# Layer norms normalized on GpSimd instead of VectorE in a one-block language-model tower

## The chip, the cores and the metric

The kernel runs on one core of a Trainium2 chip. The metric is the device time of one execution in microseconds. Five engines work side by side, each through its own instruction list: TensorE (PE; its weight loads are PEld), VectorE (DVE), ScalarE (ACT), GpSimd (POOL) and SyncE (SP, which only issues transfers). They wait for each other with semaphores that the kernel sets and waits for by hand.

## The reference

Token ids `x` (16 sequences of 128) pick rows of a table with 128 columns. Then come one attention block and one mixture-of-experts block, each behind a layer norm without scale or shift:

```python
def _layernorm(x, axis=-1, eps=1e-05):
    m = jnp.mean(x, axis=axis, keepdims=True)
    v = jnp.var(x, axis=axis, keepdims=True)
    return (x - m) / jnp.sqrt(v + eps)

h = jnp.take(w, x, axis=0)                                     # 16 x 128 x 128
h = h + attn(_layernorm(h), Wq, Wk, Wv, log_lambda)            # softmax(-dist(Q, K)^2 / 2 lam^2) V
h = h + ffn(_layernorm(h), rw, rb, w1, b1, w2, b2)
# ffn: 8 experts, gelu(x w1[e] + b1[e]) w2[e] + b2[e], summed with leaf
# probabilities of a tree of 7 sigmoid nodes (x rw + rb)
```

## The kernel before

**Tiling.** The 16 sequences are 4 groups of 4; a group is 512 tokens. One sequence's rows are a tile of 128 partitions (tokens) by 128 columns of `h`. The attention of a group and its FFN are one step of a software pipeline: while the experts of group g run, the attention of group g+1 is threaded through them. Only group 0 has nothing to hide behind; it is done in two halves of two sequences (`HALVES`: `first` and `second`), so the start of the kernel is a chain of short steps.

**Experts.** A group's 8 experts with 512 hidden columns are 16 units (`U`; two per expert, 256 hidden columns each). For each unit TensorE does `up` (three matmuls for each 128 hidden columns: weights high times input high, weights low times input high, weights high times input low), ScalarE does the GELU (L493) and mostly the high part `g_hi` (L500; for some units VectorE does it, L674), VectorE makes the low part `g_lo = g_full - g_hi` (L676), and TensorE does `down` with high, low and mixed products (L935, L936, L940). VectorE's `mix` scales an expert's output with its leaf probability and GpSimd's `add` sums it up (L379). Each engine's list is written out by hand over `for g` (groups) and `for s` (16 steps).

**Weights.** The 16 weight tiles (128x512; `w1` and `w2` of each expert) are split into high parts (ScalarE, the last four VectorE, L701) and low parts (two on VectorE, 14 on GpSimd, `weights_low`, L372). The first five low parts GpSimd does between the steps of the start; tiles 5 to 15 are spread over the first steps of group 0, one or two a step.

**A layer norm** has these steps, with `k` 0 for attention and 1 for FFN and `c` a half or a whole group:

- `moments` on VectorE: statistics, mean and variance of each sequence, then variance plus epsilon (L582, L586, L589).
- `inverse_deviation` on GpSimd: power -0.5 over 128 x 2 or 128 x 4 numbers (L363).
- `normalize` on VectorE: one tensor_scalar for each sequence, subtract the mean and multiply by the inverse deviation, into `xn` (L595).
- `norm_turn` on TensorE: transposes of `xn` (L828), for projections or experts.

There are ten of them: two halves of two sequences and then three whole groups of four, for attention and for FFN. For a whole group the attention norm's power stands at step 15 of the group before the last, `normalize` at step 1 of the next (for group 1: in step 0 of group 0) and the transposes at step 2. For the FFN norm moments are at step 9, the power at step 10, `normalize` at step 11 and the transposes at step 12. At the start GpSimd waits three times for VectorE's `normalize` before it goes on with weight tiles (`pool.wait_ge(ln_done[...])`).

**Around it.** At a group's start VectorE makes the leaf probabilities (`leaves`: two small tensor_scalars for the sides, two products, L656 to L662), TensorE transposes them (`leaf_turn`, L879), and a transfer spreads them. In GpSimd's list the indirect gathers of the table's rows stand among all this (L356): the first four for group 0, then group 1's, and those of later groups at steps 10 to 12, for statistics at step 15.

Of the kernel before, what the change touches and what calls it, by code (L numbers as in the profile page):

```python
# [6 lines left out]
def bass_lm_tower_kernel(  # L7
# [24 lines left out]
    ALU = mybir.AluOpType  # L32
# [30 lines left out]
    with ctx:  # L63
# [22 lines left out]
        moment = [sb("moment_attn", [P, GB, 2]), sb("moment_ffn", [P, GB, 2])]  # L86
        veps = [sb("veps_attn", [P, GB]), sb("veps_ffn", [P, GB])]
        rstd = [sb("rstd_attn", [P, GB]), sb("rstd_ffn", [P, GB])]
        xn = sb("xn", [P, GB, D])
# [68 lines left out]
        ln_rstd = [sem("ln_rstd_attn"), sem("ln_rstd_ffn")]  # L158
        ln_done = [sem("ln_done_attn"), sem("ln_done_ffn")]
# [75 lines left out]
        def whole(n):  # L235
            return Chunk(n, 0, GB, n + len(HALVES), pa[0], pa[1], pa[1], pa[0], (pa[0], pa[1]), pa[1],
                         ((2 * n, 0, pa[0]), (2 * n + 1, 2, pa[0])))
# [17 lines left out]
        def row_of(c, b):  # L255
            return h[:, c.group * GB + b, :]
# [91 lines left out]
        def _(pool):  # L348
# [8 lines left out]
                    out=h[:, b, :], out_offset=None, in_=tok_w,  # L357
                    in_offset=bass.IndirectOffsetOnAxis(ap=ids_cols[:, b:b + 1], axis=0)).then_inc(done, 16)

            def inverse_deviation(k, c):  # L360
                pool.wait_ge(ln_var[k], c.turn)
                part_of = batch_rows(c)
                nc.gpsimd.tensor_tensor(rstd[k][:, part_of], veps[k][:, part_of], neg_half[:, part_of],  # L363
                                        ALU.pow).then_inc(ln_rstd[k], 1)

            def weights_low(ts):
                for t in ts:
# [15 lines left out]
            first, second = HALVES  # L383
            for c in HALVES:
                for b in range(c.b0, c.b0 + c.nb):
                    gather(b, gathered_seq[b])
            inverse_deviation(0, first)
            gather(GB, gathered_group[0])
            inverse_deviation(0, second)
            for b in range(GB + 1, 2 * GB):  # L390
                gather(b, gathered_group[0])

            pool.wait_ge(shift_ready, second.turn)
            weights_low((2,))
            inverse_deviation(1, first)
            pool.wait_ge(ln_done[1], first.turn)
            weights_low((3,))
            inverse_deviation(1, second)
            pool.wait_ge(ln_done[1], second.turn)
            weights_low((4,))  # L400
            inverse_deviation(0, whole(1))
            pool.wait_ge(ln_done[0], whole(1).turn)

            later_tiles = {0: (5,), 1: (6,), 2: (7,), 3: (8,), 4: (9,), 5: (10,), 6: (11,), 7: (12, 13), 8: (14,), 9: (15,)}
            gathers = {10: (0, 1), 11: (2,), 12: (3,)}
# [1 line left out]
            for g in range(G):  # L407
                n = g + 1
                for s in range(U):
                    if n < G and s == 10:  # L410
                        inverse_deviation(1, whole(n))
                    if n + 1 < G and s == 15:
                        inverse_deviation(0, whole(n + 1))
                    if s % 2 == 0 and s > 2:
                        add(g, s // 2 - 1)
                    if g == 0 and s in later_tiles:
                        weights_low(later_tiles[s])
                    if n + 1 < G and s in gathers:
                        for b in gathers[s]:
                            gather((n + 1) * GB + b, gathered_group[n])  # L420
                if n < G:
                    add(g, E - 1)
# [142 lines left out]
        def _(dve):  # L565
# [4 lines left out]
            for j in range(S // 32):  # L570
                last = dve.transpose(ids_cols[32 * j:32 * j + 32, :], ids_rows[:, 32 * j:32 * j + 32])
# [17 lines left out]
                dve.tensor_scalar(veps[k][:, batch_rows(c)], moment[k][:, batch_rows(c), 1], LN_EPS, None,  # L589
                                  ALU.add).then_inc(ln_var[k], 1)  # L590

            def normalize(k, c):
                dve.wait_ge(ln_rstd[k], c.turn)
                for b in range(c.b0, c.b0 + c.nb):
                    last = dve.tensor_scalar(xn[:, b, :], row_of(c, b), moment[k][:, b, 0:1], rstd[k][:, b:b + 1],  # L595
                                             ALU.subtract, ALU.mult)
                last.then_inc(ln_done[k], 1)

            def queries(c):
                dve.wait_ge(kq_done, c.turn)  # L600
                dve.tensor_copy(q_side[HD:P, tokens(c)], c.kq_bank[HD:P, 0:c.nb * S]).then_inc(q_ready, 1)
# [115 lines left out]

            first, second = HALVES
            moments(0, first)
            normalize(0, first)  # L720
            moments(0, second)
            weights_low(0)
            queries(first)
            normalize(0, second)
            query_norms(first)
            shifts(first)
            queries(second)
# [3 lines left out]
            attend(first)  # L731
            moments(1, first)
            probs_turned(second)
            normalize(1, first)
            attend(second)
            moments(1, second)
            input_low(first)
            normalize(1, second)
            weights_low(1)
            input_low(second)  # L740
            moments(0, whole(1))
# [7 lines left out]
            for g in range(G):  # L749
                n = g + 1  # L750
                for s in range(U):
# [12 lines left out]
                    if s % 2 == 0 and s > 2 and s != 10:  # L764
                        mix(g, s // 2 - 1)
                    if c:
                        if s == 1 and g > 0:
                            normalize(0, c)
                        if s == 4:
                            queries(c)  # L770
                        if s == 5:
                            query_norms(c)
                            shifts(c)
                        if s == 8:
                            probs_turned(c)
                        if s == 9:
                            attend(c)
                            moments(1, c)
                        if s == 11:
                            normalize(1, c)  # L780
                        if s == 13:
                            input_low(c)
                        if s == 15:
                            router_bias(n)
# [5 lines left out]
                        split(n, s + 2 - U)  # L790
                    if s == 9:
                        mix(g, 4)
                    if g == 0 and s == 0:
                        normalize(0, c)

            g, e = G - 1, E - 1
            dve.wait_ge(down_done, g * U + UPE * (e + 1))
# [271 lines left out]
```

## Time and profile before

| | |
|---|---|
| median of 3 runs | 234.43 us (234.55, 234.43, 233.76) |
| the profiled execution | 233.39 us, span in the trace 231.6 us |
| TensorE busy | 216.3 us, 93% of the span |
| VectorE busy | 173.5 us, 75% |
| ScalarE busy | 170.3 us, 74% |
| GpSimd busy | 92.6 us, 40% |
| mean granted TensorE clock | 0.998 |

All times of single instructions come from the one profiled execution and count from its span's start. A busy share is a mean over the whole span; the first 28 us, where the start's chain runs, look different from the rest.

### The profile page before, as it was taken

To read this page: it belongs to the slowest core of one execution; us is meant where nothing else is said; L and a number is where in the kernel's file an instruction comes from. 1 tells how busy PE (TensorE), PEld (TensorE's weight loads), DVE (VectorE), ACT (ScalarE), POOL (GpSimd) and SP (SyncE) were. 2 spreads that over 40 slices of the span, in tenths; PEclk is the share of its full clock that TensorE was granted. 3 is DMA by queue.
4 is the path that set the end of the run, shared out by engine and by line. 5 is a ranking of instruction groups with operands and counts; after the bars stand their busy time and mean duration, and the time that the engine had idled before them with its cause. 6 is when DMAs were issued, how large, how long until landed. Compare 5 with 4: busy or idle time off the path is not lost.

```text
span 231.6 us, 3008 instructions
## 1 busy us (share of the span) xinstructions
PE 216.3 (93%) x1017; PEld 172.4 (74%) x1017; DVE 173.5 (75%) x315; ACT 170.3 (74%) x255; POOL 92.6 (40%) x74
## 2 busy tenths in 40 slices
PE   0798899999999989999999989999999999999992
PEld 0676776788678867888778867888778888888881
DVE  3568689999796797666496797666497776888684
ACT  2278889779587678779687778779687788767950
POOL 4666509379898260213088250203052220222222
PEclk9999999999999999999999999999999999999999
DMA  2599018000001009300001009300000009300001
GB/s 36 139 332 342 1 62 304 0 3 0 0 3 31 14 3 287 122 4 0 0 1 34 14 3 287 121 3 0 0 0 0 4 8 291 113 0 3 0 0 45
DMA packets 11261, 15.11 MB, mean 65 GB/s; under 512 B 1311, under 2 KB 7918, under 8 KB 11246
## 3 DMA queue, kind: packets, MB, share of 16 engines
q1 hardware_dynamic: 10558, 13.87, 19.0%
q0 software_dynamic: 512, 1.05, 1.6%
q8 instruction: 8, 0.13, 0.2%
q14 instruction: 7, 0.06, 0.1%
q10 hardware_dynamic: 176, 0.01, 0.0%
HBM read 13.81 MB, written 1.11 MB: 64 GB/s over the span
## 4 chain that ended last, share of the span: by engine, by line
PE 76%; DVE 12%; ACT 4%; DMA 2%; issue 2%; POOL 2%; ACTq 0%; POOLq 0%
PE hid L895 11%; PE hid L900 11%; PE hid L896 11%; PE y L935 10%; PE y L936 10%; PE y L940 10%; PE y L930 4%; DVE g_lo L676 4%; ACT g_full L493 2%; DMA h<-in_L_tok_w_dram,ids_cols 1%; PE pa L853 1%; PE pa L844 1%; ACT g_hi L500 1%; PE pa L868 1%; PE pa L828 1%
## 5 line engine op out<-in xcount | busy, mean ns | idle before, releaser
L493 ACT ACTIVATE g_full<-hid,small_t 128x512 f32<-128x512 f32 x116 | 78.6, 688 | 31.5 <-PE hid L900 30.8
L676 DVE TENSOR_TENSOR g_lo<-g_full,g_hi 128x1024 fp32r<-128x1024 f32 x58 | 81.6, 1408 | 22.2 <-ACT g_hi L500 21.6
L379 POOL TENSOR_TENSOR acc<-acc,part 128x512 f32<-128x512 f32 x27 | 38.0, 1407 | 95.8 <-DVE part L686 95.7
L895 PE MATMUL hid<-x_hi,w_hi 128*128 128x512 f32 (+1 forms) x132 | 54.8, 416 | 0.8 <-ACT x_hi L473 0.8
L900 PE MATMUL hid<-x_lo,w_hi 128*128 128x512 f32 (+1 forms) x132 | 50.5, 387 | 0.0
L896 PE MATMUL hid<-x_hi,w_lo 128*128 128x512 f32 (+1 forms) x132 | 50.5, 383 | 0.0
L935 PE MATMUL y<-g_hi,w_hi 128*128 128x512 f32 x116 | 46.6, 402 | 0.2 <-DVE acc L686 0.2
L936 PE MATMUL y<-g_hi,w_lo 128*128 128x512 f32 x116 | 45.3, 390 | 0.0
L500 ACT ACTIVATE g_hi<-g_full 128x1024 fp32r<-128x1024 f32 x41 | 43.5, 1061 | 1.3
L940 PE MATMUL y<-g_lo,w_hi 128*128 128x512 f32 x116 | 35.9, 390 | 0.0
L895 PEld LDWEIGHTS hid<-x_hi,w_hi 128*128 128x128 f32 x132 | 24.9, 188 | 7.0 <-issue 2.0
L896 PEld LDWEIGHTS hid<-x_hi,w_lo 128*128 128x128 f32 x132 | 24.9, 188 | 5.6 <-issue 1.4
L900 PEld LDWEIGHTS hid<-x_lo,w_hi 128*128 128x128 f32 x132 | 24.6, 188 | 5.4 <-DVE x_lo L641 0.2
L372 POOL TENSOR_TENSOR w_lo<-w_raw,w_hi 128x512 fp32r<-128x512 f32 x14 | 22.2, 1606 | 10.0 <-DVE xn L595 8.6
L940 PEld LDWEIGHTS y<-g_lo,w_hi 128*128 128x128 f32 x116 | 21.7, 188 | 5.1 <-DVE g_lo L676 0.4
L935 PEld LDWEIGHTS y<-g_hi,w_hi 128*128 128x128 f32 x116 | 21.8, 188 | 4.8 <-issue 0.6
L936 PEld LDWEIGHTS y<-g_hi,w_lo 128*128 128x128 f32 x116 | 21.8, 188 | 4.1
L356 POOL DMA_INDIRECT h<-in_L_tok_w_dram,ids_cols x16 | 19.0, 1190 | 5.9 <-issue 3.1
L686 DVE SCALAR_TENSOR_TENSOR part<-y,small_t,leaf_bc 128x512 f32<-128x512 f32 x27 | 20.1, 744 | 1.7 <-PE y L940 1.7
L674 DVE CAST g_hi<-g_full 128x1024 fp32r<-128x1024 f32 x17 | 14.7, 862 | 2.5 <-ACT g_full L493 2.4
L363 POOL TENSOR_TENSOR rstd_ffn<-veps_ffn,neg_half 128x4 f32<-128x4 f32 (+1 forms) x5 | 7.2, 1440 | 14.3 <-DVE veps_ffn L589 14.3
L930 PE MATMUL y<-g_whole,w_raw 128*128 128x512 f32 x24 | 11.3, 592 | 0.0
(120 smaller groups left out, 205.3 us busy)
## 6 DMA issues: line engine op xcount, KB each, us to landing
leaf_bc<-leaf_scratch SPq DMA_DIRECT2D x16, 512.0 KB, 5.4
w_raw<-in_L_ffn_w_dram SPq DMA_DIRECT2D x16, 256.0 KB, 5.1
out_dram<-h SPq DMA_DIRECT2D x3, 256.0 KB, 6.2
h<-in_L_tok_w_dram,ids_cols POOLq DMA_INDIRECT x16, 3.4
out_dram<-h SPq DMA_DIRECT2D x2, 128.0 KB, 1.8
wv_rows<-in_L_attn_Wv_dram SPq DMA_DIRECT2D x1, 64.0 KB
leaf_scratch<-leaf_t SPq DMA_DIRECT2D x4, 16.0 KB, 1.4
wkq_rows<-in_L_attn_Wk_dram SPq DMA_DIRECT2D x1, 32.0 KB
```

The lines of the kernel that those rows point to most:

```text
L372: nc.gpsimd.tensor_tensor(lo_tile(t), raw_tile(t), hi_tile(t).bitcast(f32), ALU.subtract).then_inc(w_lo_pool, 1)
L379: nc.gpsimd.tensor_tensor(acc[:, :], acc[:, :], part[:, e % 2, :], ALU.add).then_inc(added, 1)
L493: last = nc.scalar.activation(to[:, t * N:(t + 1) * N], hid[u % 2][:, t * N:(t + 1) * N], ACT.Gelu, bias=b1_t(e, kp * UT + t))
L500: nc.scalar.activation(g_hi[:, u % HS, :], g_full[:, u % 2, :], ACT.Copy).then_inc(g_hi_act, 1)
L676: dve.tensor_tensor(g_lo[:, u % HS, :], g_full[:, u % 2, :], g_hi[:, u % HS, :].bitcast(f32), ALU.subtract).then_inc(g_lo_done, 1)
L895: mm(dst, w_hi, x_hi[:, toks], start=True, stop=False)
L896: mm(dst, w_lo, x_hi[:, toks], start=False, stop=False)
L900: return mm(dst, w_hi, x_lo[:, toks], start=False, stop=True)
L930: last = mm(dst, w2_raw[:, e, k, :], whole_g(u)[:, t * N:(t + 1) * N], start=k == 0, stop=k == KT - 1)
L935: mm(dst, w2_hi[:, e, k, :], g_hi[:, u % HS, t * N:(t + 1) * N], start=k == 0, stop=False)
L936: mm(dst, w2_lo[:, e, k, :], g_hi[:, u % HS, t * N:(t + 1) * N], start=False, stop=False)
L940: last = mm(dst, w2_hi[:, e, k, :], g_lo[:, u % HS, t * N:(t + 1) * N], start=False, stop=k == KT - 1)
```

## The change

The ten normalizations move from VectorE's list to GpSimd's, directly behind the power that they need. GpSimd waits for its own power's semaphore and then does two or four tensor_scalars with the same operands, and the last of them raises `ln_done`, for which TensorE waits as before. With that GpSimd's three waits for `ln_done` go. VectorE's calls of `normalize` go; no other call changes its place in a list.

```diff
-            def inverse_deviation(k, c):
+            def normalize(k, c):
                 pool.wait_ge(ln_var[k], c.turn)
                 part_of = batch_rows(c)
                 nc.gpsimd.tensor_tensor(rstd[k][:, part_of], veps[k][:, part_of], neg_half[:, part_of],
                                         ALU.pow).then_inc(ln_rstd[k], 1)
+                pool.wait_ge(ln_rstd[k], c.turn)
+                for b in range(c.b0, c.b0 + c.nb):
+                    last = nc.gpsimd.tensor_scalar(xn[:, b, :], row_of(c, b), moment[k][:, b, 0:1], rstd[k][:, b:b + 1],
+                                                   ALU.subtract, ALU.mult)
+                last.then_inc(ln_done[k], 1)
...
-            inverse_deviation(0, first)
+            normalize(0, first)
             gather(GB, gathered_group[0])
-            inverse_deviation(0, second)
+            normalize(0, second)
             for b in range(GB + 1, 2 * GB):
                 gather(b, gathered_group[0])

             pool.wait_ge(shift_ready, second.turn)
             weights_low((2,))
-            inverse_deviation(1, first)
-            pool.wait_ge(ln_done[1], first.turn)
+            normalize(1, first)
             weights_low((3,))
-            inverse_deviation(1, second)
-            pool.wait_ge(ln_done[1], second.turn)
+            normalize(1, second)
             weights_low((4,))
-            inverse_deviation(0, whole(1))
-            pool.wait_ge(ln_done[0], whole(1).turn)
+            normalize(0, whole(1))
...
                     if n < G and s == 10:
-                        inverse_deviation(1, whole(n))
+                        normalize(1, whole(n))
                     if n + 1 < G and s == 15:
-                        inverse_deviation(0, whole(n + 1))
+                        normalize(0, whole(n + 1))
...
-            def normalize(k, c):
-                dve.wait_ge(ln_rstd[k], c.turn)
-                for b in range(c.b0, c.b0 + c.nb):
-                    last = dve.tensor_scalar(xn[:, b, :], row_of(c, b), moment[k][:, b, 0:1], rstd[k][:, b:b + 1],
-                                             ALU.subtract, ALU.mult)
-                last.then_inc(ln_done[k], 1)
```

In VectorE's list these lines go: `normalize(0, first)` behind `moments(0, first)`; `normalize(0, second)` behind `queries(first)`; `normalize(1, first)` behind `probs_turned(second)`; `normalize(1, second)` behind `input_low(first)`; and in the steps `normalize(0, c)` at s = 1 (group 0: at the end of s = 0) and `normalize(1, c)` at s = 11.

## Rows read from the trace of the kernel before

**Rows 1.** Windows: stretch, its length, busy us (count) of PE, PEld, DVE, ACT, POOL; clock; DMA.
```profile
28.00:45.00 17.00, 16.57 (x72) 12.28 (x71) 15.74 (x21) 15.65 (x26) 6.40 (x5) 1.00 0.34 125
45.00:79.00 34.00, 34.00 (x160) 27.00 (x159) 28.75 (x45) 26.01 (x37) 27.28 (x18) 1.00 0.03 9
```

**Rows 2.** Chain that ended last, 8 to 48 us: start, length, what.
```profile
9.39 0.74 POOL rstd_attn L363
...
10.15 0.61 DVE xn L595 x2
...
13.37 0.69 PE pa L853 x4
...
21.11 1.28 POOL w_lo L372
...
22.83 0.71 POOL rstd_ffn L363
```

**Rows 3.** Timeline of GpSimd, first microseconds: start, length, instruction, [idle before <- releaser].
```profile
0.72 0.20 POOL L349 MEMSET ident<- 128x128 f32 x1 [0.29 <-POOLq L1056]
...
1.17 0.29 POOL L352 TENSOR_SCALAR_AFFINE_SELECT ident<-ident 128x128 f32<-128x128 f32 x1 [0.20 <-POOL neg_half L350]
```

**Rows 4.** Timelines of GpSimd and VectorE, where both work between SBUF tiles.
```profile
35.20 6.38 POOL L372 TENSOR_TENSOR w_lo<-w_raw,w_hi 128x512 fp32r<-128x512 f32 x4 [7.18 <-DVE xn L595]
...
35.45 2.13 DVE L676 TENSOR_TENSOR g_lo<-g_full,g_hi 128x1024 fp32r<-128x1024 f32 x1 [0.32 <-ACT g_hi L500]
...
84.55 2.21 POOL L379 TENSOR_TENSOR acc<-acc,part 128x512 f32<-128x512 f32 x1 [1.71 <-DVE part L686]
...
84.39 1.21 DVE L676 TENSOR_TENSOR g_lo<-g_full,g_hi 128x1024 fp32r<-128x1024 f32 x1
85.52 2.09 DVE L595 TENSOR_SCALAR xn<-h,moment_attn,rstd_attn 128x128 f32<-128x128 f32 x4
```

**Rows 5.** Timelines of GpSimd, VectorE, TensorE and ScalarE, group 0's first units.
```profile
27.02 1.01 POOL L363 TENSOR_TENSOR rstd_attn<-veps_attn,neg_half 128x4 f32<-128x4 f32 x1 [1.11 <-DVE veps_attn L589]
...
30.05 0.21 DVE L662 TENSOR_TENSOR leaf<-leaf,side 128x32 f32<-128x32 f32 x1
...
31.03 0.67 DVE L674 CAST g_hi<-g_full 128x1024 fp32r<-128x1024 f32 x1
31.74 2.36 DVE L676 TENSOR_TENSOR g_lo<-g_full,g_hi 128x1024 fp32r<-128x1024 f32 x2
34.01 1.11 DVE L595 TENSOR_SCALAR xn<-h,moment_attn,rstd_attn 128x128 f32<-128x128 f32 x4
...
30.51 0.27 PE L879 MATMUL pa<-ident,leaf 128*32 128x128 f32 x1
...
33.02 0.73 PE L940 MATMUL y<-g_lo,w_hi 128*128 128x512 f32 x2
...
33.06 1.27 ACT L493 ACTIVATE g_full<-hid,small_t 128x512 f32<-128x512 f32 x2 [0.45 <-DVE g_lo L676]
```

**Rows 6.** Timelines of GpSimd, VectorE and TensorE, start of group 1.
```profile
81.42 1.43 POOL L363 TENSOR_TENSOR rstd_attn<-veps_attn,neg_half 128x4 f32<-128x4 f32 x1 [2.82 <-DVE veps_attn L589]
...
81.97 1.23 DVE L676 TENSOR_TENSOR g_lo<-g_full,g_hi 128x1024 fp32r<-128x1024 f32 x1
...
83.89 0.28 PE L879 MATMUL pa<-ident,leaf 128*32 128x128 f32 x1 [0.74 <-DVE leaf L662]
```

**Rows 7.** Timelines of GpSimd, TensorE and VectorE, group 0's later steps; last, the page's DMA issues.
```profile
63.56 1.93 POOL L363 TENSOR_TENSOR rstd_ffn<-veps_ffn,neg_half 128x4 f32<-128x4 f32 x1 [0.65 <-DVE veps_ffn L589]
...
73.84 0.97 POOL L356 DMA_INDIRECT h<-in_L_tok_w_dram,ids_cols  x1
...
70.67 0.60 PE L828 MATMUL pa<-ident,xn 128*128 128x128 f32 x4
...
79.86 0.86 DVE L582 BATCH_NORM_STATS2 stats_attn<-h 128x6 f32<-128x128 f32 x4
...
h<-in_L_tok_w_dram,ids_cols POOLq DMA_INDIRECT x16, 3.4
```

More of the change, by code:

```diff
@@ L719, in _ @@
             moments(0, first)
-            normalize(0, first)
             moments(0, second)
@@ L723, in _ @@
             queries(first)
-            normalize(0, second)
             query_norms(first)
@@ L733, in _ @@
             probs_turned(second)
-            normalize(1, first)
             attend(second)
@@ L737, in _ @@
             input_low(first)
-            normalize(1, second)
             weights_low(1)
@@ L766, in _ @@
                     if c:
-                        if s == 1 and g > 0:
-                            normalize(0, c)
                         if s == 4:
@@ L778, in _ @@
                             moments(1, c)
-                        if s == 11:
-                            normalize(1, c)
                         if s == 13:
@@ L792, in _ @@
                         mix(g, 4)
-                    if g == 0 and s == 0:
-                        normalize(0, c)
             g, e = G - 1, E - 1
```

## Prediction

> **What bounds the kernel now.** I read the windows first. From 45 to 79 us TensorE is busy throughout, and even between 28 and 45 us it is idle for only 17.00 - 16.57 = 0.43 us [rows 1]. So VectorE's load as such costs nothing; only a VectorE instruction that TensorE waits for does. Next I read the chain that ended last, for the stretch before 28 us, where TensorE is not yet full. The chain runs through the layer norms: power on GpSimd, then two normalizations on VectorE (0.61 us a pair), then TensorE [rows 2]. The same pair stands on it at 10.15, 20.42 and 23.57 us; one row is shown. The second half's attention norm is not on it: its transposes stand behind the first half's scores in TensorE's order, and those end at 14.06 us [rows 2]. After 28 us the timelines show two places where VectorE is just in time for TensorE: units 0 and 1 of group 0, up to 33 us [rows 5], and the leaf transposes at the start of groups 1 and 2, where TensorE already waits 0.74 us [rows 6].
>
> The view that decides the case is VectorE's timeline beside GpSimd's [rows 4]. A low part of 128x1024 takes 1.21 us alone (84.39). The one at 35.45 took 2.13, while a GpSimd weight tile ran from 35.20. GpSimd's four tiles took 6.38 us there, 1.6 each, against 1.28 for one alone [rows 2]. At 84.55 a GpSimd add of two inputs of the tile's size started under a VectorE low part and took 2.21, which is the wait until 85.60 and then 1.16; VectorE's four normalizations, next in its queue at 85.52, took 2.09 instead of the 1.11 of 34.01 [rows 4, 5]: they waited for the add. So the two engines' SBUF-to-SBUF instructions wait for each other whole, and where both have a queue they alternate.
>
> **The change, part by part.** Off VectorE: 8 normalizations in the two halves (0.61 a pair) and 24 in the later groups (1.11 to 2.09 for four) [rows 2, 4, 5]. On GpSimd: the same 32, and ten waits for its own power. Gone: GpSimd's three waits for the normalization at the start.
>
> *Price of one normalization on GpSimd.* The trace has none. Nearest: the affine select, same shape, one input, 0.29 us; below it the memset of that shape, 0.20, which reads nothing [rows 3]. From above: powers of 2 and of 4 columns take 0.71 and 1.01 [rows 2, 5], so 0.15 a column and 0.41 fixed, and 128 columns at the rate of a two-input tile (1.28 for 512) are 0.32; together 0.73. I take 0.30, because the shape and the one input are those of the select. *The wait for its own power:* the select waited 0.20 us after the memsets [rows 3]; I take 0.20.
>
> *Start.* The old hand-over is 0.03 + 0.61 (10.13 to 10.76) [rows 2]. The new one is 0.20 + 2 x 0.30 = 0.80, 0.16 more. It counts for the first attention half and for the second FFN half. The second attention half hides behind the scores that end at 14.06. The first FFN half's delay meets the pause of 0.44 between the tile's end at 22.39 and the second power at 22.83 [rows 2]. If both covers are gone it is four times 0.16. Behind the new waits on GpSimd stand the gathers of group 1; in VectorE's order their statistics come after both FFN halves. Start: +0.3. With 0.20 a piece it is -0.1, with 0.73 it is 2 to 3 x 1.0.
>
> *Group 0, the largest term.* Today GpSimd, after the power that ends at 28.03, sits idle 7.18 us until VectorE has normalized group 1, and only at 35.20 begins weight tiles 5 to 8 [rows 4, 5]. Afterwards it is through with its four normalizations near 30.7 and starts these tiles at once, since in ScalarE's order their high parts stand ahead of group 0's first GELU. So the alternation moves from 35-42 us, where TensorE lost at most 0.43, to 30-37 us, where VectorE has no slack: the leaf transposes start right behind the products that end at 30.26, and the low products of unit 1 begin at 33.02 right when their low part ends, at 32.96 [rows 5]. Walked through: the first normalization runs 28.23-28.53 and holds unit 0's low part a little. The other three alternate with the two leaf products, leaves ready 0.25 late. Tile 5 runs 30.65-31.9 and holds unit 1's high part, which ends 32.45 instead of 31.70. Tile 6 runs until 33.65, unit 1's low part until 34.85 instead of 32.97: 1.9 us late. TensorE stands in front of it. ScalarE can't cover this: its GELU of unit 3 waited for that same low part (33.06, idle 0.45 before). If the two small instructions ahead of the leaf products, which build the leaves' sides, are held as well, the last leaf product falls behind tile 5 and the same walk ends at 36.2: 3.2 us late. No row decides between them; I take 2.5. Gained back is at most the 0.43, since after 37 us VectorE has neither the tiles nor the normalizations: 2.5 - 0.4 = +2.1. If the tiles found cover, this term would be -0.4 to 0.
>
> *Leaf transposes of groups 1 and 2.* The power ends at 82.85, behind it VectorE's low part at 83.20; then come the leaf products that TensorE waits for at 83.89 [rows 6]. Normalizations now queue from 83.05. Alternating with the two products they add 0.37 us, with the sides too 0.72: 0.55 in the middle, twice, +1.1.
> The Trainium skill (SBUF — State Buffer, section "Who interferes with whom") says that a VectorE tensor_scalar between SBUF tiles may use both ports and then contends with GpSimd, one blocking the other for its whole length. The hold of the normalizations at 85.52 [rows 4] agrees for 128 columns; no row has one of 28. By the page the sides are held, and group 0 would cost 2.8 and the transitions 1.4 in place of 2.1 and 1.1.
>
> *FFN norms of whole groups:* nothing. Power until 65.49, four normalizations with at most one low part (1.2) between them, done by 68.3; the transposes start at 70.67 [rows 7]. Without that cover each microsecond counts once per group, three times. *Gathers:* behind them on GpSimd; the last starts at 73.84, lands 3.4 later at 77.2, and the statistics read it at 79.86 [rows 7]. They move by 1.4 to 2.4: still in time by 0.2 or more. *Attention norms of groups 2 and 3* are ready earlier than today, and VectorE's 2.09 at 85.52 falls away; TensorE had no wait there. SyncE's queue has no new wait.
>
> Sum: 0.3 + 2.1 + 1.1 = 3.5. The profiled execution took 233.39 us around its span of 231.6 and lies 1.04 under the median of the three runs; the four together have a mean of 234.03. On the profiled one: 236.9; on the mean: **237.5**.
>
> **Rivals.** *Dear normalizations:* GpSimd takes 0.73 rather than 0.30. Start about +2.6, group 0 +3.2 (the tiles start near 32.4, the leaves are 1.45 late), transitions 2 x 1.2: 8.2, so 242. For it: GpSimd's two-input instructions and its powers are slow. Against it: select and memset.
> *Tiles under cover:* VectorE's queue gets through unit 1 before tile 5 takes hold (its high part would have to start before 30.7), or TensorE's lead grows. Group 0 gives -0.4 to 0, start and transitions +0.3 to +1.4: near +0.5, 234.5, no change. Against it: the alternation in [rows 4] is strict.
> *Faster:* one mechanism, the relieved VectorE. If a pair on GpSimd with its wait is under 0.64 us, and VectorE's back-to-back instructions keep GpSimd out until their queue is empty, then the start gains 0.1 to 0.3, the 0.43 idle between 28 and 45 us goes, and the leaf chain is untouched: -0.7, 233.3. It decides from the point where unit 1's low part still ends within 33.0. The order at 35 to 42 us speaks against it.
> The skill (GPSIMD Engine Reference, section "Engine selection") bears on this one: it calls one-input work on GpSimd "roughly line-rate", which would put a normalization near the memset's 0.20, with 0.60 for wait and pair. That would favour the start's part of this rival, not its second condition.
>
> **Chances.** Forecast (+1.5 to +5.5) 0.58; dear 0.14; under cover 0.15; faster 0.13. A difference under 0.3% (0.7 us) can't be told from none. So slower 0.72, same 0.15, faster 0.13. The likeliest case's own range is 235.5 to 239.5. To leave out no more than 0.2, the range takes in part of the covered case and of the dear one: 234.2 to 241.
>
> **What would show it.** A group of 32 GpSimd tensor_scalars with a mean near 300 ns (more where held); four tiles from about 30.7, not 35.2; the low part of unit 1 ending 1.9 to 3.2 us later against the start's shift, with TensorE idle before its low products at 33; TensorE's wait in front of the leaf transposes 1.1 to 1.5 in place of 0.74. Wrong would be: tiles early and yet no wait at 33, or normalizations over 0.5 us with nothing beside them.

## The result, and the profile after

The changed kernel is slower: 245.60 us, median of four runs (244.86 to 250.18), against 234.09 for the kernel before in the same comparison. The ratio is 1.0498, interval [1.0461, 1.0535], so 11.5 us more where 3.5 were forecast. The direction was the forecast one; the time lies outside the range. The profiled execution took 245.48 us with a span of 243.7, which is 12.1 above the 231.6 of before, and that difference is what is taken apart here. The kernel before's own 32 times fall into two groups, 233.1 to 233.8 and 234.3 to 234.8 us, and its profiled execution belongs to the lower one, so about 1 us of the 12.1 may be no work of the change.

To find where time goes, I set the same TensorE instruction of both traces side by side and read how far it has moved. Where the shift grows, the time is lost.

| TensorE instruction | before, us | after, us | shift | grown since the row above |
|---|---|---|---|---|
| transposes of the first attention half | 10.81 | 12.16 | +1.35 | 1.35 |
| projection of the second attention half | 14.74 | 17.80 | +3.06 | 1.71 |
| transposes of the first FFN half | 21.08 | 25.32 | +4.24 | 1.18 |
| transposes of the second FFN half | 24.23 | 29.06 | +4.83 | 0.59 |
| a product with a GELU's high part, group 0 | 43.77 | 48.26 | +4.49 | -0.34 |
| leaf transposes, start of group 1 | 83.89 | 90.55 | +6.66 | 2.17 |
| transposes of the sums, group 1 | 86.81 | 95.02 | +8.21 | 1.55 |
| leaf transposes, start of group 2 | 136.28 | 146.88 | +10.60 | 2.39 |
| transposes of the sums, group 2 | 139.21 | 151.34 | +12.13 | 1.53 |

So the start costs 4.8, group 0 gives back 0.3, and each of the two transitions costs 3.7 to 3.9; after that nothing is added. Here are the rows of TensorE's timeline after (start, length, instruction, and in brackets its idle time and what ended it).

```profile
12.16 0.69 PE L813 MATMUL pa<-ident,xn 128*128 128x128 f32 x2 [2.42 <-POOL xn L367]
12.64 1.06 PE L938 MATMUL hid<-ident 128*128 128x128 f32 x4
13.50 1.06 PE L820 MATMUL pa<-xn_t,wkqv_t 128*128 128x256 f32 x2
14.35 1.49 PE L829 MATMUL hid<-wkqv_t,xn_t 128*128 128x192 f32 x4
...
25.32 0.44 PE L813 MATMUL pa<-ident,xn 128*128 128x128 f32 x2 [1.12 <-POOL xn L367]
...
29.06 0.44 PE L813 MATMUL y<-ident,xn 128*128 128x128 f32 x2 [1.08 <-POOL xn L367]
...
90.55 0.39 PE L864 MATMUL pa<-ident,leaf 128*32 128x128 f32 x1 [3.15 <-DVE leaf L657]
```

And the first ones that answer to them in the trace of before.

```profile
10.81 0.44 PE L828 MATMUL pa<-ident,xn 128*128 128x128 f32 x2 [1.32 <-DVE xn L595]
11.08 0.60 PE L953 MATMUL hid<-ident 128*128 128x128 f32 x4
11.72 0.70 PE L835 MATMUL pa<-xn_t,wkqv_t 128*128 128x256 f32 x2
12.26 0.81 PE L844 MATMUL hid<-wkqv_t,xn_t 128*128 128x192 f32 x4
```

Two things are to be seen. The wait ahead of the first transposes grew from 1.32 to 2.42. And the matmuls behind it are longer, each for the same work: 1.06 for 0.60, 1.06 for 0.70, 1.49 for 0.81. The column of the granted clock has 1.00 for this stretch in both kernels, so that it is a slower TensorE is read here from the durations; in the execution with early gathers (below) the same four products take 1.49, too, and there the column has 0.50 from 14 to 16 us. The wait before the leaf transposes of group 1 is 3.15 where it was 0.74 [rows 6].

GpSimd's normalizations come next. Two groups of the page (busy us, mean ns of one, idle before), then the shortest, median and longest of the attention ones, in ns.

```profile
L367 POOL TENSOR_SCALAR xn<-h,moment_ffn,rstd_ffn 128x128 f32<-128x128 f32 x16 | 17.8, 1119 | 0.5
L367 POOL TENSOR_SCALAR xn<-h,moment_attn,rstd_attn 128x128 f32<-128x128 f32 x16 | 16.1, 1009 | 0.5
```

```profile
L367 POOL TENSOR_SCALAR xn<-h,moment_attn,rstd_attn x16: 782/798/1616, 10.0 to 149.2; 128x128 f32<-128x128 f32 x16
```

Alone one takes 0.78 to 0.80, and (17.8 + 16.1) / 32 = 1.06 in the mean of all. I had put it at 0.30, and my upper bound at 0.73. That is what the forecast had named as wrong: "normalizations over 0.5 us with nothing beside them". GpSimd's timeline shows what this does to the work behind.

```profile
10.01 2.09 POOL L367 TENSOR_SCALAR xn<-h,moment_attn,rstd_attn 128x128 f32<-128x128 f32 x2
...
14.27 1.58 POOL L367 TENSOR_SCALAR xn<-h,moment_attn,rstd_attn 128x128 f32<-128x128 f32 x2
...
32.99 4.22 POOL L367 TENSOR_SCALAR xn<-h,moment_attn,rstd_attn 128x128 f32<-128x128 f32 x4
37.18 7.78 POOL L377 TENSOR_TENSOR w_lo<-w_raw,w_hi 128x512 fp32r<-128x512 f32 x4
...
69.85 4.88 POOL L367 TENSOR_SCALAR xn<-h,moment_ffn,rstd_ffn 128x128 f32<-128x128 f32 x4
...
83.02 1.91 POOL L356 DMA_INDIRECT h<-in_L_tok_w_dram,ids_cols  x1 [0.16 <-POOL acc L384]
...
89.62 4.09 POOL L367 TENSOR_SCALAR xn<-h,moment_attn,rstd_attn 128x128 f32<-128x128 f32 x4
```

The last gather of group 0 starts at 83.02. Before it was 73.84 [rows 7]; with the shift of 4.5 taken off it is 4.7 later. The four normalizations at 69.85 are what moved it. The weight tiles 5 to 8 start at 37.18, where they started at 35.20 [rows 4] and were forecast near 30.7. Measured against TensorE's stream, which is 4.8 late by then, they come 2.8 us earlier than before, not 4.5.

VectorE's timeline gives the other half.

```profile
33.24 1.26 DVE L671 TENSOR_TENSOR g_lo<-g_full,g_hi 128x1024 fp32r<-128x1024 f32 x1 [0.27 <-ACT g_hi L502]
...
34.72 0.18 DVE L654 TENSOR_TENSOR leaf<-side 128x16 f32<-128x16 f32 x1
34.93 0.22 DVE L657 TENSOR_TENSOR leaf<-leaf,side 128x32 f32<-128x32 f32 x1
...
36.57 3.59 DVE L671 TENSOR_TENSOR g_lo<-g_full,g_hi 128x1024 fp32r<-128x1024 f32 x2
...
86.51 0.87 DVE L584 BATCH_NORM_STATS2 stats_attn<-h 128x6 f32<-128x128 f32 x4 [2.31 <-DMA h<-in_L_tok_w_dram,ids_cols]
...
90.28 0.21 DVE L657 TENSOR_TENSOR leaf<-leaf,side 128x32 f32<-128x32 f32 x1
```

At 86.51 the statistics wait 2.31 us for the last gather (83.02 plus its landing). They stand in VectorE's order ahead of a low part and the leaf products, so these end at 90.49 and TensorE stands. Windows around this place (stretch, length, busy us of PE, PEld, DVE, ACT, POOL, then the granted clock):

```profile
83.50:90.50 7.00, 3.90 (x18) 2.88 (x16) 4.51 (x18) 3.19 (x5) 5.03 (x4) 0.96 0.03 9
90.50:94.00 3.50, 3.45 (x10) 2.75 (x11) 1.77 (x2) 1.45 (x3) 3.50 (x5) 0.60 0.14 20
```

TensorE is busy for 3.90 of 7.00 us, and in the stretch that follows the granted clock is 0.60 in the mean, so it spends part of it at the lower of its two levels (1.2 and 2.4 GHz). Of these 3.5 us, 3.5 x 0.40 = 1.4 are lost; with the 0.16 that TensorE then waits for the add in front of 95.02, this is the 1.55 that the table has behind the wait.

### The profile page after: what moved, and what is told of

It reads as the page before. It is cut to its first block, busy times and chain, and to the rows that moved or that the text cites. A ratio compares the mean times of both kernels' runs of the same rounds, so it can differ in the third digit from the quotient of the medians.

```text
span 243.7 us, 3005 instructions
## 1 busy us (share of the span) xinstructions
PE 221.1 (91%) x1017; PEld 177.2 (73%) x1017; DVE 161.5 (66%) x283; ACT 170.2 (70%) x255; POOL 127.9 (52%) x106
## 4 chain that ended last, share of the span: by engine, by line
PE 63%; POOL 17%; DVE 9%; DMA 5%; issue 3%; ACT 2%; POOLq 0%; ACTq 0%
PE hid L880 9%; PE hid L885 9%; PE hid L881 8%; PE y L920 8%; PE y L921 8%; PE y L925 8%; POOL xn L367 7%; POOL h L356 4%; DMA h<-in_L_tok_w_dram,ids_cols 4%; POOL acc L384 3%; POOL rstd_ffn L363 2%; PE pa L829 2%; PE pa L820 2%; PE pa L838 1%; DVE h L630 1%
## 5 line engine op out<-in xcount | busy, mean ns | idle before, releaser
L671 DVE TENSOR_TENSOR g_lo<-g_full,g_hi 128x1024 fp32r<-128x1024 f32 x58 | 78.8, 1361 | 35.2 <-ACT g_hi L502 34.6
L384 POOL TENSOR_TENSOR acc<-acc,part 128x512 f32<-128x512 f32 x27 | 36.4, 1348 | 81.9 <-DVE part L681 81.7
L880 PE MATMUL hid<-x_hi,w_hi 128*128 128x512 f32 (+1 forms) x132 | 55.4, 420 | 0.8 <-ACT x_hi L475 0.8
L881 PE MATMUL hid<-x_hi,w_lo 128*128 128x512 f32 (+1 forms) x132 | 51.2, 389 | 0.0
L885 PE MATMUL hid<-x_lo,w_hi 128*128 128x512 f32 (+1 forms) x132 | 51.1, 391 | 0.0
L921 PE MATMUL y<-g_hi,w_lo 128*128 128x512 f32 x116 | 45.8, 395 | 0.0
L356 POOL DMA_INDIRECT h<-in_L_tok_w_dram,ids_cols x16 | 21.5, 1342 | 5.9 <-issue 3.1
L377 POOL TENSOR_TENSOR w_lo<-w_raw,w_hi 128x512 fp32r<-128x512 f32 x14 | 23.2, 1679 | 1.5 <-DVE shift L611 1.5
L367 POOL TENSOR_SCALAR xn<-h,moment_ffn,rstd_ffn 128x128 f32<-128x128 f32 x16 | 17.8, 1119 | 0.5
L367 POOL TENSOR_SCALAR xn<-h,moment_attn,rstd_attn 128x128 f32<-128x128 f32 x16 | 16.1, 1009 | 0.5
```

The costliest lines, as they stand in the source:

```text
L356: nc.gpsimd.indirect_dma_start(out=h[:, b, :], out_offset=None, in_=tok_w, in_offset=bass.IndirectOffsetOnAxis(ap=ids_cols[:, b:b + 1], ax ...
L367: last = nc.gpsimd.tensor_scalar(xn[:, b, :], row_of(c, b), moment[k][:, b, 0:1], rstd[k][:, b:b + 1], ALU.subtract, ALU.mult)
L384: nc.gpsimd.tensor_tensor(acc[:, :], acc[:, :], part[:, e % 2, :], ALU.add).then_inc(added, 1)
L671: dve.tensor_tensor(g_lo[:, u % HS, :], g_full[:, u % 2, :], g_hi[:, u % HS, :].bitcast(f32), ALU.subtract).then_inc(g_lo_done, 1)
L880: mm(dst, w_hi, x_hi[:, toks], start=True, stop=False)
L881: mm(dst, w_lo, x_hi[:, toks], start=False, stop=False)
```

## The experiments

All are compared with the kernel before, run on the same chip. "Undo" means back to what the kernel before does.

**Gathers early.** The transition's loss: is it the late gathers, or the normalizations ahead of the leaf products? The changed kernel, with the gathers of a group issued at step 3, ahead of the FFN norm at step 10.

```diff
-            gathers = {10: (0, 1), 11: (2,), 12: (3,)}
+            gathers = {3: (0, 1, 2, 3)}
```

> The changed kernel with one edit: the four gathers of a later group stand at step 3 of GpSimd's list, not at steps 10 to 12 behind the FFN norm. Theory queue (a normalization takes 0.8 us on GpSimd, so the gathers come 4 to 5 us late, the statistics of the next group's attention norm wait for them, the leaf products stand behind the statistics, and TensorE waits 3.1 us twice and then runs a stretch at the lower clock): the leaf waits go back to about 0.7, no lower clock there, 245.6 - 7.6 = 238, ratio to the kernel before 1.015 to 1.022. Theory alternation (the recorded prediction's: GpSimd's normalizations hold up the leaf products themselves): the waits stay over 1.1 each and the time stays above 243.

Measured: 243.18 us (241.70 to 246.91), ratio 1.0377 [1.0306, 1.0448]. In the profiled execution the clock column is at 0.50 between 30 and 36.5 us, so its time is not taken apart; its transitions are read. TensorE's waits there (line, releaser: us in total, times, longest):

```profile
PE pa L931 <- POOL acc L384: 2.8, 2, 1.4
...
PE pa L864 <- DVE leaf L657: 1.5, 2, 0.7
```

VectorE's timeline in group 0, and GpSimd's at the start of group 1:

```profile
38.31 3.68 DVE L669 CAST g_hi<-g_full 128x1024 fp32r<-128x1024 f32 x1
```

```profile
93.47 4.12 POOL L367 TENSOR_SCALAR xn<-h,moment_attn,rstd_attn 128x128 f32<-128x128 f32 x4
97.56 1.26 POOL L384 TENSOR_TENSOR acc<-acc,part 128x512 f32<-128x512 f32 x1
```

The wait for the leaf products is back to the 0.74 of before, twice, and the clock column stays at 1.00 from 85 to 107 us. So the late gathers were the cause of the 3.15, and of the lower clock behind it; the normalizations ahead of the leaf products cost nothing there. But a new wait takes part of the gain: the last sum of the experts' outputs (the add) stands behind 4.12 us of normalizations, and TensorE waits 1.4 for it, twice. These 2.8 are not all that is missing to the 238 expected; some 2 us stay open. One thing in group 0 bears on the forecast: here the four weight tiles run from 36.45 for 4.99 us, and VectorE's cast of unit 1's high part, at 38.31, takes 3.68 in place of 0.67. TensorE waits 2.60 us for it.

**Whole groups only** and **start only.** The two halves of the change, each alone. The first is the changed kernel with the four half norms on VectorE again (and GpSimd's two waits for them); the second is the kernel before with only these four on GpSimd, in the changed kernel's form.

```diff
-            normalize(0, first)
+            inverse_deviation(0, first)
...
-            normalize(1, second)
+            inverse_deviation(1, second)
+            pool.wait_ge(ln_done[1], second.turn)
...
+            def normalize(k, c):
+                dve.wait_ge(ln_rstd[k], c.turn)
```

> Half of the change undone: the four halves of group 0 are normalized by VectorE again, with GpSimd's waits as before; the six norms of whole groups stay on GpSimd. Theory queue: the start's 4.8 us come back, the two transitions stay as bad: 245.6 - 4.5 = 241, ratio 1.025 to 1.035. Theory alternation: tiles 5 to 8 now start behind GpSimd's four normalizations while VectorE is at units 0 and 1, and the loss of the group sits there: a wait of over 1 us before the low products of unit 1, ratio above 1.035.

```diff
-            inverse_deviation(1, second)
-            pool.wait_ge(ln_done[1], second.turn)
+            normalize(1, second)
```

> The other half: only the four halves of group 0 are normalized by GpSimd, everything of whole groups is as before. Theory queue: +4.5 to 5 us by the end of the start (1.3 at the first transposes, 1.4 to 1.8 of a lower clock behind them, 1.1 and 0.6 at the two FFN halves), none later: 234.1 + 4.7 = 238.8, ratio 1.018 to 1.022. A rival, that GpSimd's late power for the second half is what counts: the delay would come in at the second half's transposes, not at the first's.

Measured: whole groups only 241.51 us, 1.0319 [1.0260, 1.0379]; start only 239.51 (237.88 to 241.34), 1.0218 [1.0144, 1.0291]. Their excess over 234.32 is 7.2 and 5.2, together 12.4, against 11.5 for the whole change: within their spread the two parts add up. In the first, TensorE waits for the leaf products 6.3 us in total, 3.2 at most, as in the changed kernel, and 1.40 once for the add; in group 0 it has no wait over 0.4. In the second the wait for the leaves is 1.5 in total, as before, and the start's loss is all there: TensorE's timeline has the second FFN half's transposes at 29.04, 4.81 behind the 24.23 of before. Behind that this execution has the clock column at 0.50 from 31.5 to 38.2 us, with TensorE busy throughout, which costs it some 3 us more. The 5.2, from times between 237.88 and 241.34, may hold part of that.

```profile
29.04 0.44 PE L830 MATMUL y<-ident,xn 128*128 128x128 f32 x2 [1.08 <-POOL xn L370]
```

**More fill.** How much of the start is the slower TensorE and how much the waits? The changed kernel with 28 instead of 15 of the filling matmuls that run ahead of the first transposes.

```diff
-            fill(15)
+            fill(28)
```

> The changed kernel with 28 instead of 15 filler transposes ahead of the first half's transposes, so that TensorE is not idle for the 2.4 us before them. If the lower clock behind this wait is part of the start's loss, TensorE's steps from 12 to 17 us go at full speed and 1.0 to 1.8 us come back: 244, ratio 1.042. If the loss is the hand-over and GpSimd's queue alone, nothing comes back: 245.6, ratio 1.05.

Measured: 244.57 us, 1.0456 [1.0391, 1.0520]. TensorE's timeline:

```profile
12.31 0.44 PE L813 MATMUL pa<-ident,xn 128*128 128x128 f32 x2 [1.65 <-POOL xn L367]
12.58 0.60 PE L938 MATMUL hid<-ident 128*128 128x128 f32 x4
13.22 0.70 PE L820 MATMUL pa<-xn_t,wkqv_t 128*128 128x256 f32 x2
...
16.04 0.44 PE L813 MATMUL y<-ident,xn 128*128 128x128 f32 x2 [0.50 <-POOL xn L367]
...
28.02 0.44 PE L813 MATMUL y<-ident,xn 128*128 128x128 f32 x2 [1.07 <-POOL xn L367]
```

The matmuls have the durations of before again, 0.60 and 0.70, and the second FFN half's transposes come at 28.02 instead of 29.06. So about 1.0 of the start's 4.8 hangs on the slower TensorE, and the rest, 3.8, on the waits. That it was the added matmuls that kept TensorE fast is not shown by this one execution, since three executions with 15 of them are as fast (see the last point of the next section). And with TensorE at this speed the second attention half's transposes, at 16.04, do wait for GpSimd. In the total the gain can't be told: the intervals of 1.0456 and 1.0498 overlap.

**Tiles free.** The largest term of the forecast, group 0's +2.1, did not come. Was its mechanism wrong, or was it not set off? The kernel before without GpSimd's wait for VectorE's normalization of group 1, so that weight tiles 5 to 8 start at 28 us.

```diff
-            pool.wait_ge(ln_done[0], whole(1).turn)
```

> The kernel before with one line less: GpSimd no longer waits for VectorE's normalization of group 1 before weight tile 5, so tiles 5 to 8 start behind the power near 28.0 us in place of 35.2, with no normalization on GpSimd at all. This is the recorded prediction's largest term by itself. Theory alternation: VectorE's high and low part of unit 1 alternate with whole tiles, the low part ends 1.5 to 3 us later, TensorE waits in front of its low products near 33, 234.3 + 1.5 to 2.8 = 236 to 237. Rival, that this term was no cost at all because VectorE's queue gets through: 234.3, ratio within 1.003 of 1.

Measured: 237.65 us, 1.0162 [1.0116, 1.0209]. GpSimd's, VectorE's and TensorE's timelines:

```profile
27.82 5.98 POOL L372 TENSOR_TENSOR w_lo<-w_raw,w_hi 128x512 fp32r<-128x512 f32 x4
...
30.11 1.25 DVE L655 TENSOR_SCALAR side<-th 128x28 f32<-128x28 f32 x1
31.48 1.13 DVE L658 TENSOR_TENSOR leaf<-side 128x16 f32<-128x16 f32 x1
32.64 1.23 DVE L661 TENSOR_TENSOR leaf<-leaf,side 128x32 f32<-128x32 f32 x1
...
33.92 0.39 PE L878 MATMUL pa<-ident,leaf 128*32 128x128 f32 x1 [2.95 <-DVE leaf L661]
```

Small instructions that take 0.17 to 0.22 alone take 1.13 to 1.25 here, each held by about 1 us. TensorE waits 2.95 us, and its clock is 0.74 in the mean from 34 to 40. So the hold is real, and dear where the tiles meet VectorE's leaf chain: 3.8 us in all, more than the 1.5 to 2.8 expected, which had no lower clock in them. It also bears on the question that the forecast left open: of the two sides, tensor_scalars of 28 columns, the first is held; the second, at 31.27, took 0.17. By the Trainium skill (SBUF — State Buffer, section "Who interferes with whom") a VectorE tensor_scalar between SBUF tiles can take both ports and is then blocked for the other engine's whole instruction; the 1.25 us agrees.

**Price.** What makes a GpSimd normalization cost 0.79: a fixed cost, the columns, or the operands that are one number per partition? The changed kernel with other forms in three of the halves. It leaves out the normalization of the first FFN half (constants 0 and 1 in place of mean and deviation) and the subtraction of the mean in the second.

```diff
+                    if k == 0 and c is second:
+                        for half in (slice(0, D // 2), slice(D // 2, D)):
+                            last = nc.gpsimd.tensor_scalar(xn[:, b, half], row_of(c, b)[:, half], moment[k][:, b, 0:1],
+                                                           rstd[k][:, b:b + 1], ALU.subtract, ALU.mult)
+                    elif k == 1 and c is first:
+                        last = nc.gpsimd.tensor_scalar(xn[:, b, :], row_of(c, b), 0.0, 1.0, ALU.subtract, ALU.mult)
+                    elif k == 1 and c is second:
+                        last = nc.gpsimd.tensor_scalar(xn[:, b, :], row_of(c, b), rstd[k][:, b:b + 1], None, ALU.mult)
```

> The price of a normalization by form, read from the single instructions: the changed kernel, in which the second attention half is normalized in pieces of 64 columns, the first FFN half gets a subtraction of 0 and a product with 1 as constants (so it is not normalized), and the second FFN half only the product with the inverse deviation (the mean is not subtracted). Theory per column: 128 columns with two operations take 0.79, so a piece of 64 takes about 0.45, one operation about the half of 0.79, constants as much as operands, 0.79. Theory per instruction (reading two operands of one number per partition): 64 columns take over 0.65, constants fall to about 0.3, one operand is in between.

GpSimd's timeline:

```profile
14.33 2.26 POOL L369 TENSOR_SCALAR xn<-h,moment_attn,rstd_attn 128x64 f32<-128x64 f32 x4
...
23.23 1.29 POOL L372 TENSOR_SCALAR xn<-h 128x128 f32<-128x128 f32 x2
...
26.69 1.19 POOL L374 TENSOR_SCALAR xn<-h,rstd_ffn 128x128 f32<-128x128 f32 x2
```

A piece of 64 columns takes 2.26 / 4 = 0.57, one of 128 takes 0.79 (1.58 / 2 at 14.27 after). So 64 columns are worth 0.22, which is 3.4 ns a column, and by this line through two lengths 0.35 is fixed. With constants a piece of 128 takes 0.65, and with one operation and one operand 0.60. None of the causes is all of it: about 0.35 is fixed, 0.44 goes with the columns, and of the whole 0.14 goes with the operands that are one number per partition.

**Statistics late.** If the transition is bound by what stands ahead of the leaf products in VectorE's order, then moving this away should help the kernel *before*. The statistics of the next group go from the last step of a group to step 0 of the next, behind the leaf products, and GpSimd's power goes behind the add. The first half of the edit is in GpSimd's list, the second in VectorE's.

```diff
-                    if n + 1 < G and s == 15:
-                        inverse_deviation(0, whole(n + 1))
...
+                if n + 1 < G:
+                    inverse_deviation(0, whole(n + 1))
...
+                        if n < G:
+                            moments(0, c)
...
-                    if n + 1 < G and s == 15:
-                        moments(0, whole(n + 1))
```

> The kernel before with the statistics of the next group's attention norm moved behind the leaf products and the last mix of the group before, on VectorE, and their power behind GpSimd's last add. If the 0.74 us that TensorE waits for the leaves at the start of groups 1 and 2 come from the 1.4 us of statistics ahead of them, both waits go and 1.5 us are gained: 232.8, ratio 0.992 to 0.996. If the leaves wait for something else, or the power then comes too late for the normalization at step 1, no gain: ratio 0.998 to 1.003.

Measured: 231.72 us (231.47 to 232.74), 0.9913 [0.9879, 0.9946], 0.9% faster than the kernel before. VectorE's and TensorE's timelines:

```profile
82.56 0.22 DVE L662 TENSOR_TENSOR leaf<-leaf,side 128x32 f32<-128x32 f32 x1
83.33 0.86 DVE L582 BATCH_NORM_STATS2 stats_attn<-h 128x6 f32<-128x128 f32 x4
...
83.09 0.27 PE L879 MATMUL pa<-ident,leaf 128*32 128x128 f32 x1
```

The leaf transposes come at 83.09 without a wait, 0.80 ahead of [rows 6], and those of group 2 at 134.74, 1.54 ahead of before. The kernel's wait of 0.74 was VectorE's statistics standing ahead of the leaf products.

**Mended groups.** Can whole-group norms on GpSimd be placed so that they cost nothing? Whole groups only, with the gathers at step 3 and the attention norm behind the add.

```diff
-                        normalize(0, whole(n + 1))
+                        inverse_deviation(0, whole(n + 1))
...
+                if n + 1 < G:
+                    scale(0, whole(n + 1))
```

> The changed kernel with its whole groups alone on GpSimd, and mended in two places: the gathers at step 3, and the normalizations of groups 2 and 3 behind GpSimd's last add instead of in front of it (they took 3.2 to 4 us there and TensorE waited 1.4 us for the sum). Theory queue: what whole groups cost is the order on GpSimd alone, so nearly all comes back: 234 to 236, ratio 1.000 to 1.008, unless the transposes at step 2 now wait for the normalizations. Theory alternation: the instructions on both engines cost each other 1 us a group wherever they stand: over 237.

Measured: 239.79 us, 1.0264 [1.0173, 1.0356]. TensorE's timeline, then GpSimd's and VectorE's:

```profile
61.65 1.05 PE L874 MATMUL pa<-v,prob_t 128*128 128x129 f32 x7 [1.52 <-DVE prob_t L634]
...
93.20 0.66 PE L834 MATMUL pa<-ident,xn 128*128 128x128 f32 x4 [2.05 <-POOL xn L373]
```

```profile
86.83 2.21 POOL L390 TENSOR_TENSOR acc<-acc,part 128x512 f32<-128x512 f32 x1 [1.73 <-DVE part L698]
89.03 4.12 POOL L373 TENSOR_SCALAR xn<-h,moment_attn,rstd_attn 128x128 f32<-128x128 f32 x4
...
46.55 4.98 DVE L688 TENSOR_TENSOR g_lo<-g_full,g_hi 128x1024 fp32r<-128x1024 f32 x1
```

It can't in this way. The add is early again, but now the normalizations themselves end at 93.15 and the transposes that need them wait 2.05, in both transitions. Besides, the early gathers stand ahead of an add and two weight tiles in group 0, which GpSimd then does in one go (46.66 to 50.44). VectorE's low part at 46.55 takes 4.98 beside them, where the same one takes 2.20 with whole groups only, and TensorE waits 1.52 at 61.65 for the turned probabilities, which stand behind it in VectorE's order.

**FFN groups on top of late statistics.** Only the three whole-group FFN norms on GpSimd, at step 10, over the faster kernel above; VectorE's at step 11 go.

```diff
                     if n < G and s == 10:
-                        inverse_deviation(1, whole(n))
+                        normalize(1, whole(n))
...
-                        normalize(1, c)
```

> The kernel with the late statistics, and on top of it the three FFN norms of whole groups normalized by GpSimd as in the change (gathers behind them at steps 10 to 12, as they were). Theory queue: four normalizations take 4 to 5 us on GpSimd, so the last gather starts 4 to 5 us later, near 78.5, and lands near 82; the statistics now read it near 83.3, and the transposes of the FFN norm stand at 70.7 with the normalizations done near 70.3. Nobody waits more than some tenths: ratio to the kernel before as without it, 0.99 to 0.998. Rival, that a normalization on GpSimd always costs (through what VectorE loses to it): 1.000 or more.

Measured in ten runs: 234.27 us, 1.0032 [1.0005, 1.0060]; against the 0.9913 of the kernel that it is built on, the three norms cost (1.0032 - 0.9913) x 233.8 = 2.8 us. GpSimd's and VectorE's timelines:

```profile
80.26 1.91 POOL L356 DMA_INDIRECT h<-in_L_tok_w_dram,ids_cols  x1 [0.16 <-POOL acc L387]
82.18 1.31 POOL L387 TENSOR_TENSOR acc<-acc,part 128x512 f32<-128x512 f32 x1
...
82.06 2.52 DVE L684 TENSOR_TENSOR g_lo<-g_full,g_hi 128x1024 fp32r<-128x1024 f32 x1
```

The gathers are in time here, and the FFN norm's transposes have no wait. But the add, late behind the gathers, now meets the low part that stands right ahead of the leaf products, which takes 2.52 in place of 1.21; TensorE waits 0.63 for the leaves, twice, and behind that 0.35 for the attention norm, twice, where the late statistics alone had neither wait. That is 2.0 of the 2.8. The rest isn't settled: in its profiled execution the first matmuls have the slower durations, too (1.06 for 0.60 in the four filling ones), though its start is that of before.

## Why the prediction missed, step by step

*What bounds the kernel.* That held: a VectorE or GpSimd instruction costs only where TensorE waits for it, and the long waits lie at the places named there, the start and the leaf transposes. The slower TensorE at the start and behind the leaf waits was in no term.

*Price of a normalization: 0.30.* This is the first step that failed. It measured 0.79 alone, above even the upper bound of 0.73, and 1.06 with holds. The choice went by shape and number of inputs, to the affine select; the bound worked out from the powers and the two-input tiles, 0.73, was far nearer. The Trainium skill (GPSIMD Engine Reference, section "Engine selection") has one-input work on GpSimd as "roughly line-rate"; VectorE's 0.34 against 0.79 here differs, and the measurement decides. The wait for the own power, taken as 0.20, is 0.11: a power runs from 88.08 for 1.43, the normalizations begin at 89.62.

*Start: +0.3, measured +4.8.* The pair took 2.09 and 1.58 instead of 0.61 on VectorE. The forecast counted the hand-over twice, and two to three times at the dear price. In the changed kernel three count: the first attention half (+1.35) and both FFN halves (+1.18, +0.59), 3.1 together. Three times the hand-over at the measured price, 0.11 + 1.58 against 0.03 + 0.61, gives the same sum, but not the single terms. That the second attention half stays behind the scores, as was said, held here only because the matmuls ahead of it were slow: with more fill it waits (16.04 against 13.88 before, and the first FFN half 24.28 against 21.08). The four halves there add 1.50, 0.66, 1.04 and 0.59, which are the 3.8. What no step had is the other 1.7 of the table, TensorE's slower matmuls; without them the start was 1.0 shorter.

*Group 0: +2.1, measured -0.3.* The mechanism is real, as the tiles-free kernel shows (3.8 us), but it was not set off. Four normalizations took 4.22 us, not the 2.5 of the forecast (28.23 to 30.7), so the tiles began at 37.18, when unit 1's low part (36.57) was already running, past the leaf chain and the low part that they would have held. That is a matter of 0.6 us and no merit of the change: with early gathers, where TensorE ran slower, the tiles did meet unit 1. And the normalizations themselves did not take the tiles' place: while they ran, VectorE's low part at 33.24 took 1.26 and its leaf products 0.18 and 0.22, their usual lengths. The hold of [rows 4] is one of GpSimd's two-input instructions; it was carried over to the normalization without a row.

*Leaf transposes: +1.1, measured +4.6 for the waits* (2.17 + 2.39) *and 3.1 for the clock behind them.* The wait did appear here, but not for the reason given: in the kernel with early gathers the normalizations queue at the same place, and the wait is 0.74 as before.

*FFN norms nothing, gathers "still in time by 0.2 or more".* This is the step that cost most. The gathers had 2.7 us of slack (79.86 against 77.2), and the move was worked out from 0.30 as 1.4 to 2.4. It was 4.7. The slack was right, but what became of the gathers behind it was sized by the price. That the FFN norms themselves cost nothing held, with 0.4 us to spare: they are done at 74.73, less the shift of 4.5, against 70.67. At the measured price the same sum gives a wait of 2.0, and 2.31 was measured. The rival of dear normalizations priced start, group 0 and leaf transposes anew, but left this step as it was; it came to 242 with 3.2 for group 0, a cost that wasn't there, and without the gathers.

*Attention norms nothing:* so in the changed kernel but for 0.16, and only because the leaf products are later still. With early gathers the add, which stands behind 4.1 us of normalizations, costs TensorE 1.4 in each transition.

*Open:* what makes TensorE slower in the first 18 us. Of six executions with VectorE's start, three have it (whole groups only, mended groups, FFN groups: 1.06 for the four filling matmuls), behind a first wait of 0.85, 0.94 and 1.42; three do not (the kernel before, tiles free, statistics late: 0.60), behind 1.32, 0.78 and 1.50. All four with GpSimd's start and 15 filling matmuls have it, behind 2.4 to 2.7. So a longer first wait isn't needed for it and is not shown to be its cause, and how much of the 1.7 belongs to the change isn't settled.

## What to carry to other kernels

When the price of an operation isn't in the trace, run the whole sum at the upper bound as well, with every slack in it: a slack of 0.2 that holds at the low price is a wait of 2 us at the high one, and the rivals must be priced with that too. Work moved into another engine's list delays all that stands behind it there, above all the issue of DMAs, which has no wait of its own to show until the data is late. And look at what stands ahead of the instruction that TensorE waits for: moving four statistics behind the leaf products gained 0.9% with no work given to another engine.

## What the runs showed of the hardware

A GpSimd tensor_scalar in fp32 with two operands of one number per partition took 0.57 us for 64 columns and 0.79 for 128, where VectorE took 0.34; as a line that is 0.35 and 3.4 ns a column.

The hold between the two engines isn't the same for all of GpSimd's instructions. Its two-input tiles held VectorE's small instructions for 0.95 to 1.08 us each, and where an add and two tiles ran in one go, a low part took 4.98 in place of 1.21, so the two engines don't always alternate. Its normalization held VectorE's two-input products by at most 0.05 us where no other work of GpSimd met them (1.26 at 33.24), while it was itself stretched under VectorE's work. The four behind 32.99 took 0.80, 1.41, 0.79 and 1.26, and the two long ones lie beside VectorE's low part (33.24 to 34.50) and a cast (35.86 to 36.53). The Trainium skill's rule named above (SBUF — State Buffer, section "Who interferes with whom"), that one engine blocks the other for its whole instruction, agrees with the tiles; of the normalizations, it agrees with their wait under VectorE's work, and not with VectorE's going on under theirs.

A wait of 3.15 us of TensorE was followed by a lower granted clock (0.60 in 90.5 to 94) that cost another 1.4. Behind the waits of 0.74 and 1.42 with early gathers, and of 2.05 in the mended kernel, the column stays at 1.00. The length of one wait doesn't decide it alone: with start only the column fell to 0.50 at 31.5 us, behind waits of 1.12 (at 25.30) and 1.08 (at 29.04), and behind the same two waits in the changed kernel it stayed at 1.00.
